# Later stages of a block in the next block's turns, and the extra scores by way of ScalarE and SBUF

### What does this kernel compute?

```python
scores = (Q @ K.T + u @ K.T + rel_shift(Q @ r.T + v @ r.T)) / sqrt(8)   # per head, r: sinusoids
x = layernorm(x + softmax(scores) @ V @ Wo + bo)
def fp4(x):                      # blocks of 16 along the last dim
    scale = max(max(abs(block)) / 6, 1e-12)
    return grid[searchsorted(mid, abs(x / scale))] * sign(x) * scale
h = silu(fp4(x) @ fp4(w_gate).T) * (fp4(x) @ fp4(w_up).T)               # 352 columns
out = layernorm(x + fp4(h) @ fp4(w_down).T)
```

### What does the change do?

`finish` is gone. Each of its stages gets a place, counted in places (nine to a unit) from the start of the next block; stages of the last block follow attention in the order of LAST. Their TensorE results go through the ring of three PSUM banks, with the scores, and ScalarE evicts each. In the first three blocks the elementwise work, quantization among it, runs on GpSimd in `later`, and scales and statistics on VectorE; in the last block the elementwise work runs on VectorE. The weights are quantized on GpSimd within the first units. SiLU becomes a tanh, and statistics come from bn_stats. `max_extra` takes a bank of the ring, ScalarE copies its 128 x 128 to SBUF, and VectorE reduces that. There are eight exponential buffers in place of ten, and the two halves of the projections by token lie in tensors of their own.

```diff
-ETS = 10
+ETS = 8
+    PLACES = {("values", 0): -88, ("values", 1): -52, ("values", 2): -16, ("shifts", 0): 0, ("ez", 0): 1,
+              ("next", 0): 2, ("next", 2): 3, ("values", 3): 20, ("den", 0): 22, ("rden", 0): 23, ("mean", 0): 24,
+              ("mean", 2): 25, ("mean_T", 0): 28, ("wo", 0): 30, ("sum1", 0): 32, ("sum1", 2): 33,
...
+              ("xq", 0): 47, ("xq", 2): 51, ("xq_T", 0): 61}
+    PLACES.update({("gate", y): 63 + 2 * y for y in range(TILES)})
...
+    PLACES.update({("hq", y): 76 + 7 * y for y in range(TILES)})
+    PLACES.update({("hq_T", y): 87 + 7 * y for y in range(TILES)})
...
+    W_PLACES.update({("w_quant", k): 24 + 12 * k for k in range(4)})
+    for b in range(NQ):
+        for name, place in PLACES.items():
+            if b < NQ - 1 or place < 0:
+                AT.setdefault(divmod((EXTRA + 1) * H * (b + 1) + place, EXTRA + 1), []).append((name, b))
...
+        def quantize(eng, dst, m, s, width, side, first, ready, count, total):
...
+            link(eng, eng.tensor_tensor(blocks(a_), blocks(m), wide(inv[:, side, blk], BLK), ALU.mult))
+            eng.tensor_scalar(low, a_, 1.0, HALF_GRID, ALU.min, ALU.add)
+            eng.tensor_scalar(c_, a_, 1.0, MIDS_C, ALU.max, ALU.mult)
+            link(eng, eng.tensor_scalar(a_, a_, 1.0, None, ALU.max))
+            link(eng, eng.tensor_tensor(a_, c_, a_, ALU.subtract))
+            eng.tensor_tensor(a_, c_, a_, ALU.subtract)
+            link(eng, eng.tensor_scalar(low, low, HALF_GRID + 1, None, ALU.subtract))
+            link(eng, eng.tensor_tensor(a_, a_, low, ALU.add))
+            link(eng, eng.tensor_tensor(blocks(c_), blocks(s), wide(scl[:, side, blk], BLK), ALU.mult))
+            eng.tensor_tensor(dst, a_, c_, ALU.mult).then_inc(ready, count)
...
             def _(pe):
...
                 def max_extra(u):
-                    e = half_use(u, EXTRA)
-                    take_slot(e)
+                    m = ring["extra", u]
+                    if m >= 3:
+                        pe.wait_ge(piece_taken, m - 2)
+                    o = piece(m)
...
+                def stage(key, b):
...
+                    pe.wait_ge(piece_taken, m - 2)
+                    o = piece(m)
...
+                    elif name == "xq_T":
+                        pe.wait_ge(xq_done, TILES * (b + 1))
+                        transposes(m, [(o[:, cols(k, 1, C)], xq[:, cols(k, 1, C)]) for k in range(TILES)])
...
             def _(act):
...
+                def copy_extra(u):
+                    m = ring["extra", u]
+                    act.wait_ge(piece_ready, m + 1)
+                    if u >= 2:
+                        act.wait_ge(neg_done, u - 1)
+                    act.copy(extra[:, u % 2, :], piece(m)[:, 0:128]).then_inc(piece_taken, 1)
...
+                    elif name == "gate":
...
+                        act.activation(tanh[:, y % 2, :], o[:, 0:INNER], ACT.Tanh, scale=0.5)
+                        act.copy(gate[:, y % 2, :], o[:, 0:INNER]).then_inc(piece_taken, 1)
...
             def _(dve):
                 def max_extra(u):
...
-                    dve.wait_ge(slot_ready[e % SLOTS], e // SLOTS + 1)
-                    dve.tensor_reduce(mx[:, u % H, tiles, 2], slot(e)[:, 0:128].rearrange("p (n c) -> p n c", n=TILES),
-                                      AX.X, ALU.max).then_inc(slot_taken[e % SLOTS], 1)
+                    dve.wait_ge(piece_taken, ring["extra", u] + 1)
+                    dve.tensor_reduce(mx[:, u % H, tiles, 2], extra[:, u % 2, :].rearrange("p (n c) -> p n c", n=TILES),
+                                      AX.X, ALU.max).then_inc(extra_done, 1)
...
             def _(pool):
...
                 for u in range(1, UNITS + 2):
                     for i in range(EXTRA + 1):
...
+                            mask(scored)
+                            scored += 1
+                        for key, b in AT.get((u, i), []):
+                            later(key, b)
                     if u < UNITS:
                         shift(u)
-                pool.wait_ge(w_sgn_done, 1)
-                w_fp4.pool(pool, w_sgn[:], w_scaled, 1, w_signed)
-    until_finish.close()
-    finish(nc, ctx, a, out, banks, eye32, nat, mx, nshift, xb, o_raw, wguT, wdT)
+                for key, b in LAST:
+                    later(key, b)
```

More of the change, by code:

```diff
@@ L86 @@
 W_COLS = 2 * 3 * 128 + INNER
+PAIR = 2 * INNER
 def blocks(ap):
@@ L371, in _, with attention @@
                                                ALU.subtract).then_inc(lo_done[n], 1)
[L373 to L378, removed]
+        attention(nc, ctx, a, out, banks, masks, eye32, natv, natq, early, mx, nshift, xb, part_k, part_q, xb_in,
+                  borow, wguT, wdT, qst, kst, stack_in, urow, strip, no_next, in_rest, fixed_in)
+def attention(nc, ctx, a, out, banks, masks, eye32, natv, natq, early, mx, nshift, xb, part_k, part_q, xb_in,
+              borow, wguT, wdT, qst, kst, stack_in, urow, strip, no_next, in_rest, fixed_in):
     eye, m_extra = masks[:, 0, :], masks[:, 1, :]
@@ L413, in attention @@
     w_in = sem("w_in")
-    w_mag_done = sem("w_mag_done")
-    w_sgn_done = sem("w_sgn_done")
+    w_parts = sem("w_parts")
+    w_top = sem("w_top")
     w_scaled = sem("w_scaled")
-    w_signed = sem("w_signed")
     w_quant = sem("w_quant")
-    w_T = sem("w_T")
-    w_chain = sem("w_chain")
+    wo_in = sem("wo_in")
+    half_set = sem("half_set")
+    zs_done = sem("zs_done")
+    ez_done = sem("ez_done")
+    zv_done = sem("zv_done")
+    den_done = sem("den_done")
+    rden_done = sem("rden_done")
+    att_done = sem("att_done")
+    sum_done = [sem(f"sum_done{n}") for n in range(2)]
+    stats_done = [sem(f"stats_done{n}") for n in range(2)]
+    rstd_done = [sem(f"rstd_done{n}") for n in range(2)]
+    norm_done = [sem(f"norm_done{n}") for n in range(2)]
+    x_parts = sem("x_parts")
+    x_scaled = sem("x_scaled")
+    xq_done = sem("xq_done")
+    hid_done = sem("hid_done")
+    h_parts = sem("h_parts")
+    h_scaled = sem("h_scaled")
+    hq_done = sem("hq_done")
+    stored = sem("stored")
+    dve_chain = sem("dve_chain")
+    pool_chain = sem("pool_chain")
     v_zero = sem("v_zero")
@@ new lines, in attention @@
+    PLACES.update({("gate", y): 63 + 2 * y for y in range(TILES)})
+    PLACES.update({("up", y): 64 + 2 * y for y in range(TILES)})
+    PLACES.update({("hid", y): 66 + 2 * y for y in range(TILES)})
+    PLACES.update({("h_parts", 0): 72, ("h_scale", 0): 74, ("h_parts", 2): 78, ("h_scale", 2): 80})
+    PLACES.update({("hq", y): 76 + 7 * y for y in range(TILES)})
+    PLACES.update({("hq_T", y): 87 + 7 * y for y in range(TILES)})
+    PLACES.update({("down", y): 89 + 7 * y for y in range(TILES)})
@@ new lines, in attention @@
+    PLACES.update({("sum2", y): 91 + 7 * y for y in range(TILES)})
+    PLACES.update({("stats2", y): 93 + 7 * y for y in range(TILES)})
+    PLACES.update({("rstd2", 0): 116, ("norm2", 0): 117, ("norm2", 2): 118})
+    W_PLACES = {("w_scale", 0): 18, ("w_T", 0): 90, ("w_T", 1): 92, ("w_T", 2): 94}
+    W_PLACES.update({("w_quant", k): 24 + 12 * k for k in range(4)})
+    AT = {}
+    for b in range(NQ):
+        for name, place in PLACES.items():
+            if b < NQ - 1 or place < 0:
+                AT.setdefault(divmod((EXTRA + 1) * H * (b + 1) + place, EXTRA + 1), []).append((name, b))
@@ new lines, in attention @@
+    for name, place in W_PLACES.items():
+        AT.setdefault(divmod(place, EXTRA + 1), []).append((name, 0))
+    LAST = [(name, NQ - 1) for name, place in PLACES.items() if place >= 0]
+    order = ["shifts", "ez", "next", "values", "den", "rden", "mean", "mean_T", "wo", "sum1", "stats1", "rstd1",
+             "norm1", "x_parts", "x_scale", "xq", "xq_T"]
+    LAST = [(key, NQ - 1) for name in order for key in PLACES if key[0] == name and PLACES[key] >= 0]
+    LAST += [((name, y), NQ - 1) for name, y in
+             (("gate", 0), ("up", 0), ("gate", 1), ("hid", 0), ("up", 1), ("gate", 2), ("hid", 1), ("h_parts", 0),
+              ("up", 2), ("h_scale", 0), ("hid", 2), ("gate", 3), ("up", 3), ("hq", 0), ("hid", 3), ("h_parts", 2),
+              ("hq_T", 0), ("hq_T", 1), ("down", 0), ("h_scale", 2), ("down", 1), ("hq", 2),
+              ("sum2", 0), ("stats2", 0), ("sum2", 1), ("stats2", 1), ("hq_T", 2), ("hq_T", 3), ("down", 2),
+              ("down", 3), ("sum2", 2), ("stats2", 2), ("sum2", 3), ("stats2", 3), ("rstd2", 0), ("norm2", 0),
+              ("norm2", 2))]
@@ new lines, in attention, with shifting @@
+    BANK_STAGES = ("values", "mean_T", "wo", "xq_T", "gate", "up", "hq_T", "down", "w_T")
+    ring = {}
+    def shifting(u, i):
+        return (0 < u < UNITS and i == SHIFT_AT) or (u == UNITS and i == 0)
+    for u in range(UNITS + 2):
+        for i in range(EXTRA + 1):
+            if shifting(u, i):
+                ring["shift", u - 1] = len(ring)
+            if u < UNITS and i == EXTRA:
+                ring["extra", u] = len(ring)
+            for key, b in AT.get((u, i), []):
```

(175 more changed lines are left out.)

641 lines of the change are left out of this document (196 added, 445 removed), and 2 rows, old and new, of the table PLACES.

### Where does the old version spend its time?

How to read it: one execution, slowest core, us unless ns; L and a number is a source line. 1 busy time by engine, 2 the same in 40 slices (tenths; PEclk the granted TensorE clock), 3 DMA queues, 4 the chain that set the end, 5 groups by cost and what they waited for, 6 DMA issues and landing times. The chain is left out here.

```text
span 999.7 us, 50105 instructions
## 1 busy us (share of the span) xinstructions
PE 847.4 (85%) x21425; PEld 636.6 (64%) x21425; DVE 810.9 (81%) x1225; ACT 740.2 (74%) x1374; POOL 289.5 (29%) x1002
## 2 busy tenths in 40 slices
PE   4759999999999999999999999999999973453252
PEld 2416777777777777777777777777777753242242
DVE  4358989889898889898888988898988935689784
ACT  4517989889898989898888989898989852332321
POOL 3362233322232322223233323223322241112211
PEclk9758999999999999999999999999999987675775
DMA  9731112221122211122211122222122000000000
GB/s 241 214 94 50 53 51 58 58 60 54 52 54 56 63 56 55 52 56 58 61 54 53 52 56 61 57 57 53 52 55 63 13 6 0 1 0 0 12 10 21
DMA packets 38970, 54.23 MB, mean 54 GB/s; under 512 B 8921, under 2 KB 30361, under 8 KB 38553
## 3 DMA queue, kind: packets, MB, share of 16 engines
q1 hardware_dynamic: 35840, 48.86, 17.6%
q10 hardware_dynamic: 2912, 2.19, 0.9%
HBM read 44.98 MB, written 5.77 MB: 51 GB/s over the span
## 5 line engine op out<-in xcount | busy, mean ns | idle before, releaser
L647 ACT ACTIVATE et<-banks 128x512 f32<-128x512 f32 x1088 | 645.5, 599 | 79.2 <-PE banks L575 30.4
L575 PE MATMUL banks<-qst,kst 98*32 98x512 bf16 (+3 forms) x4864 | 423.0, 347 | 0.3 <-DMA qst<-shT 0.3
L700 DVE CUSTOM_DVE_ANT_0 masked_scores<-banks,strip 128x1024 bf16<-128x1024 f32 x272 | 333.1, 1225 | 58.0 <-PE banks L528 37.2
L601 PE MATMUL banks<-et,vst 128*32 128x128 f32 x8704 | 349.5, 272 | 7.8 <-ACT o_raw L659 5.5
L705 DVE TENSOR_REDUCE mx<-banks 128x1 f32<-128x1024 f32 x240 | 293.9, 1225 | 34.6 <-PE banks L522 15.3
L601 PEld LDWEIGHTS banks<-et,vst 128*32 128x32 f32 x8704 | 260.6, 109 | 66.9 <-ACT et L647 15.2
L522 PE MATMUL banks<-kst,qst 96*32 96x512 bf16 (+13 forms) x2560 | 189.6, 341 | 13.2 <-DMA qst<-parts_q 7.2
L528 PE MATMUL banks<-kst,qst 96*32 96x512 bf16 (+11 forms) x2496 | 193.5, 348 | 2.4 <-DVE mx L711 2.0
L575 PEld LDWEIGHTS banks<-qst,kst 98*32 98x32 bf16 x4864 | 161.1, 96 | 34.2 <-ACT et L647 2.6
L522 PEld LDWEIGHTS banks<-kst,qst 96*32 96x32 bf16 x2560 | 78.1, 97 | 53.5 <-issue 30.7
L528 PEld LDWEIGHTS banks<-kst,qst 96*32 96x32 bf16 x2496 | 79.0, 98 | 35.8 <-DVE mx L705 3.3
(11 more groups left out here) (141 smaller groups left out, 745.5 us busy)
## 6 DMA issues: line engine op xcount, KB each, us to landing
kst<-parts_k SPq DMA_DIRECT2D x128, 96.0 KB
kst<-parts_k SPq DMA_DIRECT2D x128, 64.0 KB
qst<-parts_q SPq DMA_DIRECT2D x128, 48.0 KB
kst<-parts_k SPq DMA_DIRECT2D x128, 32.0 KB
qst<-parts_q SPq DMA_DIRECT2D x128, 32.0 KB
parts_q<-prt SPq DMA_DIRECT2D x21, 128.0 KB, 4.7
turn_sb<-turn SPq DMA_DIRECT2D x8, 256.0 KB, 8.0
qst<-parts_q SPq DMA_DIRECT2D x128, 16.0 KB
```

What stands on the lines that cost most here:

```text
L575: ins = pe.matmul(o[32 * g:32 * g + 32, cols], kst[0:STACK_ROWS, r, v, j], qst[0:STACK_ROWS, r, v, cols], start=(cols.start == 0), stop=(c ...
L601: ins = pe.matmul(pv_bank[32 * x:32 * x + 32, out_cols], vst[:, u % 3, jb, :], et[:, g, 128 * x:128 * x + 128], start=(p == 0), stop=(p == T),
L647: act.activation(et[:, n % ETS, :], piece(m), ACT.Exp, scale=SCALE).then_inc(piece_taken, 1)
L700: dve.tensor_tensor_reduce(out=masked_scores[:, e % SLOTS, :], in0=slot(e), in1=strip[:, at:at + 1024], scale=1.0, scalar=-3.0e38, op0=ALU ...
```

### How long did it take before?

| | before |
|---|---|
| median of 3 runs | 1003.53 us |
| profiled execution, its own time | 1001.47 us |
| its span | 999.7 us |
| TensorE (PE) busy | 847.4 us, 85% |
| VectorE (DVE) busy | 810.9 us, 81% |
| ScalarE (ACT) busy | 740.2 us, 74% |
| GpSimd (POOL) busy | 289.5 us, 29% |
| mean granted clock of TensorE | 0.918 |

### What was expected?

TensorE was taken to set the pace through attention, with engines mostly waiting for one another behind it. The sum was 1003.5 - 114 (end) + 40 (TensorE's added work) + 35 (GpSimd stalls) = 965 us, range 932 to 1002 us.

### Did it help?

Run time went up by 10.3%.

The kernel became slower: 1106.66 us (median of 4 runs, 1105.82 to 1109.92) against 1003.1 us (1002.51 to 1005.93) measured beside it. The ratio is 1.1032, with a 95% interval of 1.1001 to 1.1063. The profiled execution's span is 1103.9 us.

The account below looks back on a forecast made before the run.

Parts of the forecast that it names:

- What leaves the end: Behind attention: only the last block stays there, an estimated 70 us instead of 184 us, which removes 114 us.
- TensorE's added work: In attention, where TensorE is full: three quarters of about 50 us of matmuls and transposes for four blocks adds about 40 us.
- ScalarE's slack: In attention: ScalarE's 10% slack, widened by 40 us, should about hold the new evictions and 64 copies of extra scores.
- Stalls on GpSimd: In three blocks' attention: ten-operation quantizations of 7 us hold up masks and TensorE's value products, 35 us in all.
- The way to the other side: In attention: GpSimd bursts, about 60 us a block, exposed nearly whole with eight exponential buffers; 120 us, 1050 us; slower: 0.10.
- The extra scores: In attention: 64 copies of them on ScalarE, which its 10% slack, widened by 40 us, should about hold.

### Why was the prediction wrong?

The prediction was 965 us (932 to 1002); 1106.7 us was measured, against 1003.1 us before. The main cause of the loss is that the change puts the FP4 quantization of the weights and of three blocks on GpSimd mostly in long unbroken runs ahead of the masks and shifts that TensorE's work needs next: with each quantization there cut to one operation (the FP4 rounding left out), and nothing else changed, the kernel took 976.5 us, 130 us less; with the same operations dealt out singly it took 82 us less.

- *What leaves the end.* The prediction let one block alone take 70 us behind attention instead of 184 us for four, 114 us off. The trace has 67.4 us instead of 183.7, 116 us off. Right; the 70 us was a guess above a quarter of 184 with no row behind it, so that it came so close is in part luck.
- *TensorE's added work.* It was put at 40 us, by scaling the matmul time of the old finish with its clock. With quantization cut to one operation and four buffers for gate and up, attention is 75 us longer than before, with TensorE busy 60 us more at a clock of 1.00. Right in kind, too small by 20 to 35 us. The scaling was wrong: three quarters of the old finish's 76.5 us unscaled are 57 us, near the 60 us measured, and a product of gate and up took 538 ns in the old finish, at a mean clock of 0.67, and 511 ns among the scores at 1.00. Why the full clock shortened it so little the runs do not show.
- *ScalarE's slack.* It was to hold the new evictions. In that same kernel ScalarE is busy 698.7 of 811 us, and TensorE waits for it 16 us instead of 5.5; apart from these 10 us or so this held.
- *Stalls on GpSimd.* This is the step that failed. The prediction put 35 us over three blocks on them. With the quantization cut to one operation those blocks took 212.2, 213.3 and 213.1 us instead of 250.5, 254.0 and 245.4: 111 us of stalls. Another 19 us went with the weights' quantization in the first block (177.4 us instead of 196.2), on which the sum had put nothing, and 17 us, also put at nothing, with ScalarE's wait on the hidden product, removed by two more buffers. The mechanism was the one named (masks behind a run of ten operations); its size was not. First, a run was put at 7 us, ten times half of a 704-column multiply of 1386 ns; on 352 columns it takes 10.6 us, because none of its operations takes as little as half of 1386 ns and those of one input take the longest, as the rows after show (GpSimd, mean ns of one):

```profile
L581 POOL TENSOR_SCALAR q_low<-q_a 128x352 f32<-128x352 f32 x15 | 21.0, 1400 | 1.3
...
L586 POOL TENSOR_SCALAR q_low<-q_low 128x352 f32<-128x352 f32 x15 | 16.4, 1093 | 0.0
...
L584 POOL TENSOR_TENSOR q_a<-q_c,q_a 128x352 f32<-128x352 f32 x15 | 14.0, 935 | 1.2
```

  Second, the prediction took most of a run to hide, without a reason. The six runs of the third block last 59.5 us together, and the block took 40.7 us longer with them than with them cut: two thirds showed. Third, the price of the clock was left out: behind an 8.31 us gap TensorE was granted 0.50 for 6.3 us, and the attention part as a whole 0.93 instead of 1.00. TensorE was busy there for 830.1 us; the same matmuls took 783.0 us, at 1.00, in the kernel with quantization cut and four buffers.
- *Which results are waited for.* Without masks (the quantization left in place) the kernel took 1017.3 us; with the shift moved to VectorE as well, 988.1 us; so some 89 us go with the masks, and some 29 with the shift, with the caution that the first run also takes the masks' work off GpSimd and the second puts the shift's on VectorE.
- *The order of the work.* With the same operations dealt out one to a place the kernel took 1024.2 us, 82 us less. What remained were above all waits for quantized results (30.0 us on TensorE): GpSimd, busy for 12.6 to 13.7 us in three units of the third block, was then late as a whole. So the order counts for 82 of the 130 us, and the amount of work for much of the rest.
- *The way to the other side.* The prediction named it: runs on GpSimd, 60 us a block, exposed nearly whole because only eight exponential buffers are left, 120 us, 1050 us. It had the length of the runs and the size of the stalls about right (59.5 and 111 us) and gave a slower kernel a chance of a tenth; whether eight buffers are the reason no run shows. Its 1050 us still falls short, mainly by the moved work (75 us instead of 40), the hidden product (17 us) and the weights (19 us). With 130 + 17 us for the stalls and 75 us for the moved work the sum is 1003 - 116 + 75 + 147 = 1109 us, against 1106.7 measured; it has to close, as its terms are differences between these runs.
- *The extra scores.* They were expected to be held by ScalarE's slack. With this part undone alone, the kernel took 1106.5 us: no difference that can be measured. In the undisturbed units they save 0.13 us (11.15 against 11.28 us).

### What carries over to other kernels?

An engine with 70% idle time is not free if a tightly coupled stage needs small results from it every few microseconds: what counts first is the longest unbroken run put ahead of such a result, set against the slack of the one that waits (82 of 130 us here), and then whether all that must be done between two results fits there. Before moving work to another engine, cost each kind of operation there from rows of that kind. A stall of the engine that sets the pace is paid twice where its clock falls behind the gap (here 98 us of idle time and 47 us of slower matmuls, between the changed kernel's attention part and that with quantization cut and four buffers).

### What was not expected of the hardware?

On GpSimd the price of a one-input operation (tensor_scalar) depends on what it computes. On 128x352 a minimum and an addition took 1400 ns, and a subtraction alone 1093 ns, more than a two-input multiply or subtraction (782 to 935 ns); but an addition and a multiplication by constants, in the hidden product, took 480 ns. On VectorE, in the last block, one input is cheaper than two throughout (mean ns of one; the GpSimd row first):

```profile
L626 POOL TENSOR_SCALAR tanh<-tanh 128x352 f32<-128x352 f32 x12 | 5.8, 480 | 0.0
...
L584 DVE TENSOR_TENSOR q_a<-q_c,q_a 128x704 f32<-128x704 f32 x2 | 1.8, 893 | 0.1
...
L626 DVE TENSOR_SCALAR tanh<-tanh 128x352 f32<-128x352 f32 x4 | 1.4, 340 | 6.0 <-ACT up L917 6.0
...
L581 DVE TENSOR_SCALAR q_low<-q_a 128x704 f32<-128x704 f32 x2 | 1.1, 526 | 0.1
```

By column GpSimd is thus 935 x 2 / 893 = 2.1 times slower on two inputs, 1400 x 2 / 526 = 5.3 times on the minimum and addition, and 480 / 340 = 1.4 times on the addition and multiplication. The Trainium skill, "GPSIMD Engine Reference", section 4.1, puts GpSimd at about half of VectorE's speed for two inputs, with which this trace agrees (2.1), and at roughly full rate for one input, which the last comes near (1.4) and the minimum and addition does not (5.3); the measurement decides. Why they differ the runs do not show.
